# First attention: transposed scores on 64-row halves of the array instead of 26-row strips

## The chip, the cores and the metric

The kernel runs on one core of a Trainium2 chip. The metric is the device time of one execution in microseconds (us). The kernel is one launch with no collective; TensorE, VectorE, ScalarE, GpSimd and the DMA queues work on it side by side and meet by semaphores.

## The reference, cut to what matters

The reference is a block of two gated layers, each an attention over a context and a feed-forward part. The change is in the first attention, a differential one with 16 heads of width 8, whose queries and keys are split in two halves of width 4. So there are 32 score maps per batch, 8 batches, 256 queries and 256 keys:

```python
q = decoder_feature @ Wq.T                       # decoder_feature: layernorm of x, [8, 256, 128]
k = encoder_feature @ Wk.T                       # encoder_feature: ctx_1024
v = encoder_feature @ Wv.T
q = q.reshape(b, t, 2 * HEADS, half).transpose(0, 2, 1, 3)      # 32 maps of width 4
k = k.reshape(b, n, 2 * HEADS, half).transpose(0, 2, 1, 3)
v = v.reshape(b, n, HEADS, dh).transpose(0, 2, 1, 3)
att = jax.nn.softmax(jnp.einsum('bhtd,bhnd->bhtn', q, k) * scale, axis=-1)
att = att.reshape(b, HEADS, 2, t, n)
att = att[:, :, 0] - lam * att[:, :, 1]
out = jnp.einsum('bhtn,bhnd->bhtd', att, v)
```

After it come a mixture-of-experts layer with eight experts, a second attention with 16 heads of width 64, and a low-rank mixture at the end. They do not change.

## The kernel before, in words

All eight batches are worked on by one core, in a software pipeline. In the first attention the queries and keys of a batch lie in `qaug[s]` and `kaug[s]`, three slots s that the batches use in turn. The 32 score maps are sorted in 8 groups g of 4 maps r (`ROWT = 4`). Map r owns the 32 partitions from 32 r on, of which 24 hold the products' parts (a width of 4, in six pairs of three bf16 parts each, so that the product is nearly that of float32) and two more hold the negated row maximum in `qaug` and ones in `kaug`. In `kaug[s][:, g, r, :]` only map r's own partitions are filled; everything else in that column block is zero, since `kaug` is cleared once at the start (lines 604 and 1327). In `qaug[s][:, g, :]` all four maps lie one under the other.

Each map is multiplied twice. `score_a` (line 711) computes queries by keys for the row maxima only: VectorE reduces each map in `max_a` (line 1350), `split_max` splits the negated maxima into two bf16 parts, TensorE transposes them (`turn_max`, line 735), ScalarE copies them to `mT` and the SP queue writes them into the two extra rows of `qaug`. `score_b` (line 738) then computes keys by queries, with the maximum already subtracted by those two rows. ScalarE takes the exponential of it into `pexp` (line 1146), and `times_v` (line 758) multiplies `pexp` with the values, 18 columns for each of the four maps of a group, in four column strips of the array.

`score_a` uses 64 partitions of both operands: the upper or lower half of the array. It takes two maps at a time, in the order `HEAD_ORDER = (0, 2, 1, 3)`, so that the two lie in different halves. `score_b` takes the maps in the order 0, 1, 2, 3, two at a time, each on its own 26 partitions from 32 r on (`rows_of`, line 709). For both, a step is four matmuls: two token tiles t by two maps.

The order of TensorE's work is written out by hand. A batch has 16 steps k. In each step TensorE runs `score_b(b, k)`, then `score_a(b + 1, k)`, then the value step `times_v` of three steps ago; at some steps `turn_max` (line 735) or `turn_o` (line 785, the transposes of the finished output) comes in between. The last batch has no `score_a`. `score_a` waits for `a_used` (VectorE has read the bank, three banks in turn), `score_b` for `exp_done` (ScalarE has read the bank, three other banks), `times_v` for the exponentials of its group. On VectorE a step is two row maxima, and once in eight steps `combine` (lines 1371 to 1374) and `split_max` (lines 1359 and 1360). On ScalarE a step is two exponentials, and once in eight steps the copies `copy_max` and `save_o`.

Line numbers are those of the kernel before; in the changed kernel all lines behind line 720 are lower by one. The second attention, which the change leaves alone, has a similar product on 64-partition halves, at line 949.

Of the kernel before, what the change touches and what calls it, by code (L numbers as in the profile page):

```python
# [14 lines left out]
P = 128  # L15
# [11 lines left out]
ROWT, GROUPS = 4, 8  # L27
# [7 lines left out]
KROWS = PAIRS * SUBW  # L35
MROWS = 2
SLOTS = 3
VCOLS = HEADW_A + 1
VPAIR = 2 * VCOLS
LAMBDA_INIT = 0.8  # L40
SCALE_A = SUBW ** -0.5
PRING = 8
A_TILES = ROWT * GROUPS
HEAD_ORDER = (0, 2, 1, 3)
# [100 lines left out]
def build(nc, I, out):  # L145
    with ExitStack() as ctx:
        def sb(name, shape, dt=F32, scope=ctx):
            return scope.enter_context(nc.sbuf_tensor(name, shape, dt))
# [62 lines left out]
        vp = sb("vp", [P, TILES * HEADS_A * VPAIR + VCOLS], F32, attn0)  # L211
        qaug = [sb(f"qaug{i}", [P, GROUPS, SEQ], BF16, attn0) for i in range(SLOTS)]
        kaug = [sb(f"kaug{i}", [P, GROUPS, ROWT, SEQ], BF16, attn0) for i in range(SLOTS)]
# [19 lines left out]
        pexp = [sb(f"pexp{i}", [P, 2, TPB, SEQ], F32, loop_a) for i in range(PRING)]  # L233
# [189 lines left out]
        def max_bank(unit):  # L423

            return BANK_A[unit % len(BANK_A)]

        def head_bank(head):

            return BANK_B[head % len(BANK_B)]
# [239 lines left out]
        def _(pe):  # L669
# [37 lines left out]
                do_job(n)  # L707

            def rows_of(r):
                return slice(P // ROWT * r, P // ROWT * r + KROWS + MROWS)  # L710

            def score_a(b, s, pair):

                g = 2 * pair // ROWT
                unit = b * A_TILES + 2 * pair
                if unit + 1 >= len(BANK_A):
                    pe.wait_ge(a_used, unit + 2 - len(BANK_A))
                for t in range(TPB):
                    for i in range(2):
                        r = HEAD_ORDER[(2 * pair + i) % ROWT]  # L720
                        rows = slice(P // 2 * (r // 2), P // 2 * (r // 2 + 1))
                        mm = nc.tensor.matmul(ps[:, max_bank(unit + i), SEQ * t:SEQ * t + SEQ],  # L722
                                              qaug[s][rows, g, P * t:P * t + P], kaug[s][rows, g, r, :],
                                              start=True, stop=True)
                mm.then_inc(a_full, 2)

# [11 lines left out]
            def score_b(b, s, turn, k):  # L738

                g = k // 2  # L740
                if k == 0:
                    pe.wait_ge(aug_loaded[s], (turn + 1) * (16 * LOADS))
                    pe.wait_ge(m_loaded[s][0], (turn + 1) * (16 * MROWS))
                if k == B_TILES // 2:
                    pe.wait_ge(m_loaded[s][1], (turn + 1) * (16 * MROWS))
                head = 2 * (b * B_TILES + k)
                if head + 1 >= len(BANK_B):
                    pe.wait_ge(exp_done, head + 2 - len(BANK_B))
                for t in range(TPB):
                    for r in range(2):  # L750
                        h4 = 2 * (k % 2) + r
                        mm = nc.tensor.matmul(ps[:, head_bank(head + r), SEQ * t:SEQ * t + SEQ],  # L752
                                              kaug[s][rows_of(h4), g, h4, P * t:P * t + P], qaug[s][rows_of(h4), g, :],
                                              start=True, stop=True)
                mm.then_inc(b_full, 1)

            def times_v(b, h, last):

                g, nt = h // TPB, h % TPB
                q, u = g // 2, g % 2  # L760
                half = q // 2
                if nt == 0:
                    pe.wait_ge(exp_done, 2 * (b * B_TILES + 2 * g + 2))
                if nt == 0 and g % HALF == 0:
                    if b * 2 + half >= 2:
                        pe.wait_ge(o_scaled, b * 2 + half - 1)
                    if half == 0:
                        pe.wait_ge(m_copied, b * 2 + 2)
                    elif not last:
                        pe.wait_ge(m_copied, b * 2 + 3)  # L770
                at = SEQ * (q % 2)
                for r in range(ROWT):
                    head = (b * TPB + nt) * HEADS_A + (GROUPS * r + g) // 2
                    first = head * VPAIR + (0 if u else VCOLS)
                    mm = nc.tensor.matmul(ps[P // ROWT * r:P // ROWT * r + VPAIR, BANK_O[half], at:at + SEQ],  # L775
                                          vp[:, first:first + VPAIR], pexp[(2 * g + r // 2) % PRING][:, r % 2, nt, :],
                                          start=u == 0 and nt == 0, stop=u == 1 and nt == TPB - 1)
                if nt == TPB - 1:
                    mm.then_inc(pv_done, 1)
# [19 lines left out]
            for a in range(A_TILES):  # L799
                if a % 2 == 0:  # L800
                    score_a(0, 0, a // 2)
                if a % 2 == 1 and JOBS_EARLY + a // 2 < len(JOBS):
                    do_job(JOBS_EARLY + a // 2)
                if a == A_TILES // 2 + 3:
                    turn_max(0, 0)
# [4 lines left out]
            def step(b, s, turn, first, last):  # L810
                for k in range(B_TILES):
                    score_b(b, s, turn, k)
                    if not last:
                        if k == 0:
                            pe.wait_ge(aug_loaded[(s + 1) % SLOTS], (turn + (s + 1) // SLOTS + 1) * (16 * LOADS))
                        score_a(b + 1, (s + 1) % SLOTS, k)
                    if k == TURN_LAG:
                        turn_o(b, 0)
                    if k == TURN_LAG - B_TILES // 2 and not first:
                        turn_o(b - 1, 1)  # L820
                    if k >= PV_LAG:
                        times_v(b, k - PV_LAG, last)
                    elif not first:
                        times_v(b - 1, B_TILES - PV_LAG + k, False)
                    if k == MAX_AT[0] and not last:
                        turn_max(b + 1, 0)
                    if k == MAX_AT[1] and not first:
                        turn_max(b, 1)
# [3 lines left out]
            for h in range(B_TILES - PV_LAG, B_TILES):  # L832
                times_v(last_b, h, True)
# [810 lines left out]
```

## Time and profile before

| | us |
|---|---|
| median of 3 runs | 608.02 |
| the three runs | 607.58, 608.02, 610.06 |
| the profiled execution, its own time | 611.53 |
| its span from first to last instruction | 609.5 |
| TensorE busy (matmul) | 518.9 |
| VectorE busy | 442.7 |
| ScalarE busy | 344.2 |
| GpSimd busy | 206.9 |
| mean granted TensorE clock | 0.916 |

The span is divided into stages that have different limits, so the busy times of the whole say little about one of them. The first attention takes the stretch from about 27 to 242 us: up to 56 us the maxima of batch 0, mixed with the projections of all batches; from 56 to about 219 us the steps of batches 0 to 6; then the steps of batch 7. In the names of the profile PE is TensorE's matmul, PEld its weight load, DVE VectorE, ACT ScalarE, POOL GpSimd. A matmul's own duration includes its way through the array, so that four matmuls of 0.27 us each can be done in 0.39 us.

### The profile page before, as it was taken

Reading aid. Unit: us, or ns where it says so; the run is one execution under the profiler, and the core shown is the slowest. Engines: PE = TensorE matmul, PEld = TensorE weight load, DVE = VectorE, ACT = ScalarE, POOL = GpSimd, SP = SyncE. Lnnn points to the kernel's source line nnn. Section 1 sums busy time; section 2 is a strip of 40 time slices with the busy share of each in tenths; the row PEclk is TensorE's granted clock in tenths of the full one; section 3 lists DMA queues with packets and bytes.
Section 4 is the critical chain, followed back from the end, with each engine's and each line's share of the span. In section 5 each row is a group of like instructions: output and inputs, shape, how many; then the busy total and the mean of one; then the engine's idle time right before and its main releaser. Section 6 shows DMA issues by size and latency. Waiting matters only on the chain.

```text
span 609.5 us, 15694 instructions
## 1 busy us (share of the span) xinstructions
PE 518.9 (85%) x6530; PEld 330.6 (54%) x6530; DVE 442.7 (73%) x1006; ACT 344.2 (56%) x623; POOL 206.9 (34%) x171
## 2 busy tenths in 40 slices
PE   4575999999999986727985899999999999998694
PEld 2332233333332322627984478787877787887491
DVE  7586899999999982397756676667676767666534
ACT  2244687888888887310432675656575747564230
POOL 4189001101101111453000266455464646365041
PEclk9888699999999999556997999999999999999957
DMA  6313324263231000800000000000000000000002
GB/s 180 94 44 77 86 62 102 75 197 87 75 84 30 3 3 2 276 0 0 2 2 18 33 3 22 2 18 3 18 3 19 2 2 3 1 2 4 0 1 69
DMA packets 38654, 26.01 MB, mean 43 GB/s; under 512 B 5960, under 2 KB 35512, under 8 KB 38456
## 3 DMA queue, kind: packets, MB, share of 16 engines
q1 hardware_dynamic: 36672, 24.13, 14.3%
q8 instruction: 52, 0.85, 0.6%
q10 hardware_dynamic: 1912, 0.89, 0.6%
q14 instruction: 18, 0.15, 0.1%
HBM read 15.20 MB, written 7.34 MB: 37 GB/s over the span
## 4 chain that ended last, share of the span: by engine, by line
PE 57%; DVE 26%; ACT 9%; issue 4%; POOL 2%; ACTq 1%; DMA 1%; DVEq 0%; POOLq 0%
DVE nmax L1350 10%; PE ps L949 7%; PE ps L929 6%; PE ps L989 5%; ACT pexp L1146 4%; PE ps L722 4%; PE ps L775 3%; PE ps L935 3%; PE ps L752 3%; PE ps L967 2%; DVE onehot L1467 2%; PE ps L968 2%; PE ps L908 2%; PE ps L969 2%; PE ps L980 2%
## 5 line engine op out<-in xcount | busy, mean ns | idle before, releaser
L1350 DVE TENSOR_REDUCE nmax<-ps 128x2 f32<-128x512 f32 x256 | 159.8, 685 | 12.4 <-PE ps L722 10.7
L654 POOL TENSOR_TENSOR pclo<-pclip 128x1024 f16<-128x1024 f32 x64 | 123.9, 1936 | 115.4 <-DVE pclip L1562 115.4
L1146 ACT ACTIVATE pexp<-ps 128x512 f32<-128x512 f32 x256 | 139.2, 597 | 31.2 <-PE ps L752 28.1
L775 PE MATMUL ps<-pexp,vp 128*18 128x256 f32 x1024 | 81.5, 392 | 0.6 <-ACT mT L1089 0.4
L1562 DVE TENSOR_SCALAR pclip<-pclip 128x1024 f32<-128x1024 f32 x64 | 47.7, 746 | 46.4 <-ACT pclip L1249 46.0
L1249 ACT ACTIVATE pclip<-ps 128x1024 f32<-128x1024 f32 x64 | 65.6, 1025 | 15.8 <-PE ps L949 12.7
L967 PE MATMUL ps<-v,pclip 128*128 128x65 f16 x512 | 67.1, 193 | 3.1 <-DVE on L1534 3.1
L968 PE MATMUL ps<-v,pclip 128*128 128x64 f16 x512 | 67.3, 195 | 0.0
L970 PE MATMUL ps<-v,pclo 128*128 128x65 f16 x512 | 67.1, 193 | 0.0
L969 PE MATMUL ps<-v,pclo 128*128 128x64 f16 x512 | 67.0, 192 | 0.0
L722 PE MATMUL ps<-kaug,qaug 64*128 64x256 bf16 x512 | 52.5, 285 | 16.9 <-DVE nmax L1350 12.0
L625 POOL TENSOR_TENSOR od<-ov 128x256 f32<-128x256 f32 x8 | 5.8, 720 | 166.0 <-DVE ov L1374 166.0
L752 PE MATMUL ps<-qaug,kaug 26*128 26x256 bf16 x512 | 51.3, 279 | 7.2 <-ACT pexp L1146 5.0
L967 PEld LDWEIGHTS ps<-v,pclip 128*128 128x128 bf16 x512 | 50.0, 98 | 6.2 <-issue 4.8
L969 PEld LDWEIGHTS ps<-v,pclo 128*128 128x128 f16 x512 | 50.7, 99 | 0.0
L968 PEld LDWEIGHTS ps<-v,pclip 128*128 128x128 bf16 x512 | 50.2, 98 | 0.6
L970 PEld LDWEIGHTS ps<-v,pclo 128*128 128x128 f16 x512 | 49.4, 96 | 0.0
L1231 ACT ACTIVATE v<-ps 128x512 f16<-128x512 f32 x32 | 19.4, 606 | 50.9 <-PE ps L935 50.9
L752 PEld LDWEIGHTS ps<-qaug,kaug 26*128 26x128 bf16 x512 | 14.5, 93 | 59.7 <-ACT pexp L1146 51.6
L1525 DVE TENSOR_TENSOR qk_parts<-ps,qk_parts 128x512 f16<-128x512 f32 x64 | 43.7, 683 | 2.7 <-ACT qk_parts L1229 2.7
L949 PE MATMUL ps<-qk_parts,qk_parts 64*128 64x256 f16 x512 | 45.4, 269 | 0.0
L722 PEld LDWEIGHTS ps<-kaug,qaug 64*128 64x128 bf16 x512 | 14.9, 95 | 50.8 <-DVE nmax L1350 43.4
(237 smaller groups left out, 990.0 us busy)
## 6 DMA issues: line engine op xcount, KB each, us to landing
qk_dram<-parts SPq DMA_DIRECT2D x90, 64.0 KB, 2.1
qaug<-qk_dram SPq DMA_DIRECT2D x32, 96.0 KB
kaug<-qk_dram SPq DMA_DIRECT2D x30, 96.0 KB
w<-in_L_ffn_w SPq DMA_DIRECT2D x1, 2048.0 KB, 8.5
wkv<-in_L_xattn_Wkv SPq DMA_DIRECT2D x1, 1024.0 KB, 5.8
out<-x SPq DMA_DIRECT2D x4, 256.0 KB, 2.4
cx<-in_ctx SPq DMA_DIRECT2D x1, 896.0 KB, 7.8
tok_b<-latT SPq DMA_DIRECT2D x7, 128.0 KB, 2.0
```

What stands on the lines that cost most here:

```text
L654: nc.gpsimd.tensor_tensor(pclo[m % RING_B][:], pclip[m % RING_B][:], clip_hi_of(m), ALU.subtract).then_inc(s_low, 1)
L722: mm = nc.tensor.matmul(ps[:, max_bank(unit + i), SEQ * t:SEQ * t + SEQ], qaug[s][rows, g, P * t:P * t + P], kaug[s][rows, g, r, :], start ...
L752: mm = nc.tensor.matmul(ps[:, head_bank(head + r), SEQ * t:SEQ * t + SEQ], kaug[s][rows_of(h4), g, h4, P * t:P * t + P], qaug[s][rows_of(h ...
L775: mm = nc.tensor.matmul(ps[P // ROWT * r:P // ROWT * r + VPAIR, BANK_O[half], at:at + SEQ], vp[:, first:first + VPAIR], pexp[(2 * g + r // ...
L949: mm = nc.tensor.matmul(ps[:, 2 * (m % 2) + r, SEQ * t:SEQ * t + SEQ], parts_of[a][rows, 1, P * t:P * t + P], parts_of[c][rows, 0, :], sta ...
L967: nc.tensor.matmul(whole, high, v[:, nt, 0:HEADC_B], start=nt == 0, stop=False)
L968: nc.tensor.matmul(width, high, v[:, nt, VLOW_B:VCOLS_B], start=False, stop=False)
L969: nc.tensor.matmul(width, low, v[:, nt, VLOW_B:VCOLS_B], start=False, stop=False)
L970: mm = nc.tensor.matmul(whole, low, v[:, nt, 0:HEADC_B], start=False, stop=nt == TPB - 1)
L1146: nc.scalar.activation(pexp[k % PRING][:, r], ps[:, head_bank(2 * (b * B_TILES + k) + r), :].rearrange("p (n t) -> p n t", n=TPB), ACT.Exp ...
L1249: nc.scalar.activation(pclip[m % RING_B][:], ps[:, 2 * (m % 2):2 * (m % 2) + 2, :].rearrange("p r (n t) -> p r n t", n=TPB), ACT.Exp, scal ...
L1350: nc.vector.tensor_reduce(nmax[g // HALF][:, :, r, g % HALF], ps[:, max_bank(b * A_TILES + a), :].rearrange("p (t n) -> p t n", t=TPB), AX ...
```

## The change

`rows_of` now gives the half of the array in which map r lies, 64 partitions, and both score functions use it. `score_b` takes its maps in `HEAD_ORDER`, so that the two maps of a step are in different halves: maps 0 and 2 in even steps, 1 and 3 in odd ones. The exponentials of a map therefore lie in another slot of `pexp`, and `times_v` looks the slot up by `HEAD_ORDER.index(r)`. The instructions of every engine and queue, their number, their order and the semaphores they wait for are the same as before.

```diff
             def rows_of(r):
-                return slice(P // ROWT * r, P // ROWT * r + KROWS + MROWS)
+                return slice(P // 2 * (r // 2), P // 2 * (r // 2 + 1))
...
                     for i in range(2):
                         r = HEAD_ORDER[(2 * pair + i) % ROWT]
-                        rows = slice(P // 2 * (r // 2), P // 2 * (r // 2 + 1))
                         mm = nc.tensor.matmul(ps[:, max_bank(unit + i), SEQ * t:SEQ * t + SEQ],
-                                              qaug[s][rows, g, P * t:P * t + P], kaug[s][rows, g, r, :],
+                                              qaug[s][rows_of(r), g, P * t:P * t + P], kaug[s][rows_of(r), g, r, :],
                                               start=True, stop=True)
...
                     for r in range(2):
-                        h4 = 2 * (k % 2) + r
+                        h4 = HEAD_ORDER[2 * (k % 2) + r]
                         mm = nc.tensor.matmul(ps[:, head_bank(head + r), SEQ * t:SEQ * t + SEQ],
                                               kaug[s][rows_of(h4), g, h4, P * t:P * t + P], qaug[s][rows_of(h4), g, :],
                                               start=True, stop=True)
...
                     mm = nc.tensor.matmul(ps[P // ROWT * r:P // ROWT * r + VPAIR, BANK_O[half], at:at + SEQ],
-                                          vp[:, first:first + VPAIR], pexp[(2 * g + r // 2) % PRING][:, r % 2, nt, :],
+                                          vp[:, first:first + VPAIR], pexp[(2 * g + HEAD_ORDER.index(r) // 2) % PRING][:, HEAD_ORDER.index(r) % 2, nt, :],
                                           start=u == 0 and nt == 0, stop=u == 1 and nt == TPB - 1)
```

## Rows read from the trace of the kernel before

**Rows 1.** The page, costliest groups: line, engine, operation, tiles, busy and mean ns, idle before.

```profile
L1350 DVE TENSOR_REDUCE nmax<-ps 128x2 f32<-128x512 f32 x256 | 159.8, 685 | 12.4 <-PE ps L722 10.7
L722 PEld LDWEIGHTS ps<-kaug,qaug 64*128 64x128 bf16 x512 | 14.9, 95 | 50.8 <-DVE nmax L1350 43.4
```

**Rows 2.** Windows, loop and last batch: length, busy of PE, PEld, DVE, ACT, POOL; clock.

```profile
72.03:219.60 147.57, 138.73 (x1766) 45.93 (x1761) 144.95 (x278) 122.20 (x238) 11.23 (x30) 1.00 0.28 75
219.60:241.78 22.18, 17.31 (x218) 5.69 (x214) 9.82 (x56) 19.46 (x37) 2.11 (x6) 1.00 0.01 2
```

**Rows 3.** Groups of VectorE in 72.03 to 219.6 us; last column is idle time before.

```profile
L1350 DVE TENSOR_REDUCE nmax<-ps 128x2 f32<-128x512 f32 x210 | 130.5, 685 | 1.0 <-PE ps L722 0.3
...
L1371 DVE RECIPROCAL rs<-ps 128x32 f32<-128x32 f32 x13 | 4.5, 348 | 0.0
```

**Rows 4.** Timeline of a half batch in the loop: start, us taken, engine, line, tiles.

```profile
159.66 0.35 DVE L1371 RECIPROCAL rs<-ps 128x32 f32<-128x32 f32 x1
...
169.56 0.66 PE L785 MATMUL ps<-ident,oT 128*128 128x128 f32 x4
170.14 0.63 PE L775 MATMUL ps<-pexp,vp 128*18 128x256 f32 x8
170.70 0.39 PE L752 MATMUL ps<-qaug,kaug 26*128 26x256 bf16 x4
...
170.88 0.35 DVE L1371 RECIPROCAL rs<-ps 128x32 f32<-128x32 f32 x1
...
171.03 0.39 PE L722 MATMUL ps<-kaug,qaug 64*128 64x256 bf16 x4
...
171.91 0.39 PE L752 MATMUL ps<-qaug,kaug 26*128 26x256 bf16 x4
```

**Rows 5.** Chain of waits in order of time, 163 to 171 us: start, us, what.

```profile
166.34 0.09 PE ps L735 x2
...
168.91 0.39 PE ps L752 x4
...
169.67 1.29 DVE nmax L1350 x2
```

**Rows 6.** Groups of TensorE in 72.03 to 219.6 us: busy us, mean ns.

```profile
L752 PE MATMUL ps<-qaug,kaug 26*128 26x256 bf16 x424 | 41.4, 273 | 1.1
L722 PE MATMUL ps<-kaug,qaug 64*128 64x256 bf16 x416 | 40.7, 274 | 7.7 <-DVE nmax L1350 7.6
```

**Rows 7.** Timeline of TensorE in the second attention, 420 us: line 949.

```profile
420.23 0.38 PE L949 MATMUL ps<-qk_parts,qk_parts 64*128 64x256 f16 x4
420.45 0.27 PE L949 MATMUL ps<-qk_parts 64*128 64x256 f16 x2
```

**Rows 8.** Timeline at half clock, 67 to 72 us, TensorE and VectorE.

```profile
67.23 0.60 PE L752 MATMUL ps<-qaug,kaug 26*128 26x256 bf16 x4
67.77 0.61 PE L722 MATMUL ps<-kaug,qaug 64*128 64x256 bf16 x4
68.31 1.06 PE L775 MATMUL ps<-pexp,vp 128*18 128x256 f32 x8
...
69.30 0.60 PE L752 MATMUL ps<-qaug,kaug 26*128 26x256 bf16 x4
...
70.38 0.96 PE L775 MATMUL ps<-pexp,vp 128*18 128x256 f32 x8
70.49 1.29 DVE L1350 TENSOR_REDUCE nmax<-ps 128x2 f32<-128x512 f32 x2 [0.78 <-PE ps L722]
71.27 0.39 PE L752 MATMUL ps<-qaug,kaug 26*128 26x256 bf16 x4
...
72.03 1.29 DVE L1350 TENSOR_REDUCE nmax<-ps 128x2 f32<-128x512 f32 x2 [0.25 <-PE ps L722]
```

**Rows 9.** Windows at half clock and behind it; columns as in rows 2.

```profile
64.20:71.11 6.91, 6.91 (x58) 1.39 (x56) 4.49 (x8) 3.70 (x7) 0.00 (x0) 0.50 0.34 95
71.11:75.00 3.89, 3.54 (x52) 1.08 (x48) 3.57 (x9) 3.06 (x6) 0.00 (x0) 1.00 0.30 81
```

## The prediction

> **What bounds the kernel now.** I read the costliest groups first, then the windows, then single steps in the timeline and the chain of waits. Of the groups only the first attention touches the edited lines. Its most expensive one is VectorE's row maximum at line 1350, 256 times 0.685 us [rows 1]. The windows cut that attention into a steady loop from 72.0 to 219.6 us and a last batch up to 241.8 us [rows 2]. In the steady loop VectorE is busy 144.95 of 147.57 us, TensorE 138.73 and ScalarE 122.20: VectorE sets the pace, and TensorE is not far behind. The reader should look at what VectorE's idle time consists of. The idle time ahead of the row maximum is 1.0 us in the whole loop [rows 3]; the other 1.6 us (147.57 - 144.95 = 2.62, less 1.0) lie ahead of VectorE's own short chains, which wait for VectorE itself. So even an infinitely fast TensorE could take 1.0 us out of these 147.57.
>
> The loop's period can be read from one reciprocal of `combine` to the next: 159.66 to 170.88 us, 11.22 us for eight steps, 13 such half batches in the loop [rows 4, 3]. TensorE's step, where it waits for nobody, is 170.70 to 171.91 us, 1.21 us from one start of line 752 to the next [rows 4]. Eight of these are 9.68 us; the extra transposes of a half batch add 170.14 - 169.56 = 0.58 (line 785) [rows 4] and 0.09 (line 735) [rows 5], together 10.35 us. TensorE has 0.87 us of slack in each half batch, 0.11 us a step.
>
> **What the change adds, removes and moves.** The order of instructions and their semaphores is the same on all five queues; counts, bytes and DMAs too. What differs is which rows of the array four matmuls of `score_b` use, which heads share a step, and which slot of `pexp` the value matmuls read. The added rows hold zeros in one of the two operands, so no work is added that takes time by rows: a matmul of line 722 with 64 rows takes 274 ns, one of line 752 with 26 rows 273 ns [rows 6]. Term: 0.0 us, bounds 0 and 0.001 us each.
>
> The new head pairs cost nothing. A value step waits for both score steps of its group before and after, so the reordering inside the group (heads 0,2 then 1,3) makes no one later. The wait for the maxima's rows in `score_b` already covers all four heads of a group. Cover: the same `exp_done` count as before.
>
> What may be saved is the seam between line 752 and line 722, which before changes from 32-row tiles to 64-row tiles and afterwards does not. From the first matmul of 752 to the first of 722 are 171.03 - 170.70 = 0.33 us [rows 4]. Where 64-row matmuls follow each other without such a change, in the second attention's line 949, two pairs take 420.45 - 420.23 = 0.22 us, so one pair 0.11 us [rows 7]; the first pair of a group takes about 0.01 more. So 0.23 of the 0.33 is needed and **0.10 us per step** is the seam. The seam is not visible by itself as a drain, so I bound it: 0 (something else fills the same gap) to 0.10 us (all of it goes). I take 0.10, because line 949 is the nearest row: same tile height, same 256 columns, two halves side by side. TensorE thus gets 7 batches x 16 steps x 0.10 = 11 us of free time. The last batch has no line 722, so nothing goes there.
>
> How much of this reaches the end is another question:
>
> *Steady loop.* The remaining waits of VectorE for TensorE are 1.0 us less the 0.25 us at 72.03 [rows 3, 8], so 0.75 us in 13 half batches, 0.06 us each. The chain of waits shows one: TensorE starts line 752 at 168.91, when ScalarE has freed its bank, line 722 comes behind it, and VectorE goes on at 169.67 [rows 5]. One seam of 0.10 lies on that piece and is larger than 0.06, so the wait goes completely: **-0.75 us**. After that VectorE has nobody left to wait for but itself; the rest of the 11 us turns into longer waits of TensorE for `a_used`. Bounds: 0 and -0.75 us.
>
> *The stretch at half clock.* From 64.2 to 71.1 us the granted clock is 0.50, that is 1.2 GHz, and TensorE is busy all 6.91 us; from 71.1 on the clock is 1.0 [rows 9]. Here TensorE is the bound: a step takes 69.30 - 67.23 = 2.07 us, VectorE needs 1.29 for its two maxima and waits 0.78 (one such wait of three stands there) [rows 8]. Line 752 to line 722 is 67.77 - 67.23 = 0.54; the streaming of 0.22 to 0.23 doubles to between 0.44 and 0.46, leaving 0.08 to 0.10 for the seam. Three seams (steps 4 to 6) bring line 775 forward from 70.38 to about 70.08. But the clock rises at 71.1 whatever the kernel's progress is: the value step now runs wholly at half clock and takes 69.30 - 68.31 = 0.99 instead of 71.27 - 70.38 = 0.89, so line 752 moves only from 71.27 to 71.07; its own seam adds some 0.08, less a little of it at half clock. VectorE's wait that ends at 72.03 moves with it: **-0.25 us**. Bounds: 0 and -0.4 us (four seams of 0.10).
>
> *Last batch.* ScalarE is busy 19.46 of 22.18 us [rows 2] and paces it; the lines 752 and 775 alternate and their seam (64 or 32 rows to full height) stays. 0.0 us, moved earlier with the loop's end.
>
> Sum: -0.75 - 0.25 = -1.0 us. The profiled execution took 611.53 us (span 609.5), so 610.5; it stands 3.5 us over the median of 608.02. From the median I forecast **607.0 us**, 0.16% less, which a measurement of this kernel will hardly tell from nothing (about 0.5%, 3.0 us).
>
> **Weighed against a rule.** Inside line 722 and line 949 the weights of the second pair go into the same row halves in which the first pair is still streaming, and the pairs nevertheless follow at 0.11 us [rows 7], against some 95 ns for one load [rows 1]; the loads are hidden. The Trainium skill, "TensorE: Matmul & The Clock Gate", Part 3, "The mechanism", says that weight loads overlap running matmuls only where the row groups differ. By that rule the change would bring line 722's loads into the groups that line 752 occupies, an exposed load would take the seam's place, and the sum would be 0.0 us instead of -1.0. The trace does not agree with the rule as worded there: line 949 shows six pairs on the same halves without such a gap.
>
> **Rivals.**
>
> *Nothing moves, 608.0 us.* The seam is not from the change of tile height, or a weight load of 0.095 us [rows 1] fills it. For it: loads and seam are of one size. Against it: line 949 [rows 7]. Chance 0.12.
>
> *The clock rises earlier, 606.0 to 604.7 us.* TensorE's work in the stretch at half clock changes in kind. Nothing in the rows says that the rise comes earlier, nor that it cannot; it came 6.9 us after TensorE had begun to work without pause [rows 9]. If it came half way, some 3.4 us earlier, 3.4 / 2.07 = 1.65 steps would take VectorE's 1.29 instead of 2.07 [rows 8]: -1.3 us, which with the loop's -0.75 gives 606.0. If it came at 64.2 at once, VectorE's three waits of 0.78 and the 0.25 would go: -2.6, in all 604.7. Chance 0.26, of which 0.12 for the latter.
>
> *The two heads no longer run side by side, slower.* If the pairs of line 752 ran one after the other, a step would lose two more times 0.11 to 0.12 us and gain the seam: +0.13, in eight steps 1.04, and TensorE's half batch would be 10.35 + 1.04 = 11.4 us. The decisive point is the slack of 0.87 us (0.11 us a step): beyond it TensorE replaces VectorE as the pace-setter. Price (11.4 - 11.22) x 13 = 2.3 us, plus in the half-clock stretch, where TensorE is the bound, four steps x 2 x 0.13 = 1.0, so about 611.4 us. Against it: line 722 uses just these halves and four of its matmuls take 0.39 us, as long as four of line 752 [rows 4]. Chance 0.06.
>
> A remainder of 0.06 is for clock edges that fall differently elsewhere, either way.
>
> **How the numbers follow.** The forecast has 0.50 (own range 606.2 to 608.5), the earlier clock 0.26, no effect 0.12, lost concurrency 0.06, the rest 0.06. Faster by over 0.5% are the full earlier rise and a sixth of the rest: 0.13. Slower are lost concurrency and a third of the rest: 0.08. The same is 0.79. The range goes from 604.4, which takes in the full earlier rise, to 609.4, which takes in no effect with the scatter of the runs shown (607.58 to 610.06 before).
>
> **What would show it.** Right: line 722 starts about 0.23 us after line 752 instead of 0.33; VectorE's idle time before line 1350 in the loop falls from 1.0 us to some 0.2, its period from 11.22 to 11.16; TensorE's idle time ahead of line 722 grows; the second batch's maxima start some 0.25 us sooner. Wrong: a period well under 11.16 us, a seam still at 0.33, groups of line 752 longer than 0.39 us, or a half-clock stretch that ends before 71.

## The result and the profile after

The changed kernel takes 606.06 us (median of 20 runs, 604.22 to 609.24), the kernel before, timed beside it, 610.09 us (20 runs, 607.58 to 612.16). The ratio is 0.9946 with a 95% interval of 0.9928 to 0.9964; it is taken over the runs and not from the two medians, which differ by 4.0 us. A second comparison (experiment 10) gave 0.9954 (0.9924 to 0.9984). So the change saves about half a per cent, some 3 us, where I forecast 0.16%, 1.0 us. The measured time lies within the forecast's range, 0.9 us below the forecast 607.0 us; the direction was right and the size was too small by a factor of about three. That 607.0 stands so near is partly luck: I had counted from 608.02 us, the median of three runs, and twenty runs of the kernel before have their median at 610.09.

The profiled execution took 605.34 us (span 603.3) against 611.53 (609.5). This is a larger difference than that of the medians, so the two profiles are compared by stage and not by their totals. The first mark of each stage is a VectorE instruction that stands in the timeline of both:

| stage | before, us | after, us | difference |
|---|---|---|---|
| start to batch 0's first maximum | 28.04 | 27.12 | -0.91 |
| to batch 1's first maximum | 32.02 | 31.97 | -0.05 |
| to batch 1's first split (first CAST) | 13.29 | 11.34 | -1.96 |
| to batch 7's last split: the steady loop | 145.86 | 144.41 | -1.45 |
| to the end of the first attention | 24.30 | 24.33 | +0.02 |
| to the first one-hot of the experts | 22.71 | 20.35 | -2.36 |
| to the first hidden layer | 25.69 | 24.85 | -0.84 |
| all that follows | 317.53 | 318.92 | +1.39 |

The code that the change touches is in the rows 2 to 5 of this table, and the loop is where I expected it to work. First the seam in the loop, in the timeline of TensorE and VectorE after the change (start, us taken, engine, line; compare [rows 4]):

```profile
155.84 0.35 DVE L1370 RECIPROCAL rs<-ps 128x32 f32<-128x32 f32 x1
...
166.78 0.39 PE L751 MATMUL ps<-qaug,kaug 64*128 64x256 bf16 x4
166.95 0.35 DVE L1370 RECIPROCAL rs<-ps 128x32 f32<-128x32 f32 x1
167.01 0.38 PE L721 MATMUL ps<-kaug,qaug 64*128 64x256 bf16 x4
...
167.88 0.28 PE L751 MATMUL ps<-qaug,kaug 64*128 64x256 bf16 x2
```

Line 721 now starts 0.23 us after line 751, where line 722 started 0.33 us after line 752 (at other steps line 721 starts later, because it waits for VectorE). TensorE's step without a wait is 167.88 - 166.78 = 1.10 us instead of 1.21. The half batch takes 166.95 - 155.84 = 11.11 us instead of 11.22. The seam is 0.10 us, as forecast, and the matmuls keep their length. The windows of the same stretch (columns as in [rows 2]), and the group of the maxima between the first and the last CAST alone (as in [rows 3]), before and after:

```profile
66.72:215.20 148.48, 136.69 (x1798) 49.33 (x1793) 145.94 (x282) 124.33 (x242) 11.22 (x30) 1.00 0.30 79
215.20:240.03 24.83, 17.62 (x220) 5.91 (x216) 10.67 (x63) 19.76 (x39) 3.73 (x10) 1.00 0.01 2
```

```profile
L1350 DVE TENSOR_REDUCE nmax<-ps 128x2 f32<-128x512 f32 x208 | 129.2, 685 | 0.8
L1349 DVE TENSOR_REDUCE nmax<-ps 128x2 f32<-128x512 f32 x208 | 127.8, 682 | 0.7
```

Here something does not fit the prediction. The idle time before the maxima should have gone from 1.0 us to about 0.2, with hardly anything left in this part of it; it went from 0.8 to 0.7, and the loop nevertheless gained 1.45 us. VectorE is busy 98% of the stretch in both kernels. What changed is the pace inside the rows of maxima. In the timeline, twelve maxima without another instruction between them, in the kernel before, after the change, and in experiment 4 below, and last a row of four of the changed kernel:

```profile
163.44 7.52 DVE L1350 TENSOR_REDUCE nmax<-ps 128x2 f32<-128x512 f32 x12
```

```profile
159.63 7.41 DVE L1349 TENSOR_REDUCE nmax<-ps 128x2 f32<-128x512 f32 x12
...
167.90 2.48 DVE L1349 TENSOR_REDUCE nmax<-ps 128x2 f32<-128x512 f32 x4
```

```profile
160.48 7.32 DVE L1349 TENSOR_REDUCE nmax<-ps 128x2 f32<-128x512 f32 x12
```

One maximum is reported as 0.68 us long, but in the row of four the next begins (2.48 - 0.68) / 3 = 0.60 us after the one before: neighbours overlap by 0.08 us in the record. Twelve at that pace are 0.68 + 11 x 0.60 = 7.28 us. The kernel before took 0.24 us more, the changed one 0.13, experiment 4 0.04. These are waits for TensorE. A wait shorter than the overlap leaves no gap and so no idle time; a longer one shows only the part beyond it. Over 13 half batches it was some 3.1 us, not 0.75.

Narrow windows of the same rows show where the waits lie, in the kernel before and after the change:

```profile
163.44 3.67 DVE L1350 TENSOR_REDUCE nmax<-ps 128x2 f32<-128x512 f32 x6
167.12 2.49 DVE L1350 TENSOR_REDUCE nmax<-ps 128x2 f32<-128x512 f32 x4
169.67 1.29 DVE L1350 TENSOR_REDUCE nmax<-ps 128x2 f32<-128x512 f32 x2
```

```profile
159.63 6.06 DVE L1349 TENSOR_REDUCE nmax<-ps 128x2 f32<-128x512 f32 x10
165.75 1.29 DVE L1349 TENSOR_REDUCE nmax<-ps 128x2 f32<-128x512 f32 x2
```

Six maxima at 0.60 us would bring the seventh of the kernel before to 163.44 + 6 x 0.60 = 167.03 us; it starts at 167.12, 0.09 us late. The eleventh is 0.14 us late against the tenth, and 0.02 us lie in between. After the change the first ten follow each other without a wait, and the eleventh is still 0.14 us late. The same holds in all 13 half batches of every profile of the two kernels: from the sixth maximum to the seventh 0.68 to 0.69 us before and 0.60 after, from the tenth to the eleventh some 0.74 us before and 0.73 to 0.74 after. So the change did not shorten the wait at the eleventh, which is the one in the chain that the prediction read [rows 5]. It removed the one at the seventh. That one comes from TensorE's own order of work, in the timeline of the kernel before:

```profile
164.18 0.39 PE L722 MATMUL ps<-kaug,qaug 64*128 64x256 bf16 x4 [0.36 <-DVE nmax L1350]
165.39 0.39 PE L722 MATMUL ps<-kaug,qaug 64*128 64x256 bf16 x4
166.15 0.28 PE L735 MATMUL ps<-identb,mpart 128*32 128x128 bf16 x2
166.68 0.39 PE L722 MATMUL ps<-kaug,qaug 64*128 64x256 bf16 x4
```

In a row of maxima VectorE needs 2 x 0.60 = 1.20 us for a step. TensorE's step of 1.21 us (165.39 - 164.18) about kept up, and the step with the two transposes of line 735, 166.68 - 165.39 = 1.29 us, did not. With 0.10 us less per step it does. At the eleventh, line 751 waits for ScalarE, and the saved time only makes this wait longer. In the whole loop TensorE's idle time ahead of this line rose from 1.0 us (73.36 to 219.22 us before) to 2.4 (70.44 to 214.84 us after, columns as in [rows 6]):

```profile
L751 PE MATMUL ps<-qaug,kaug 64*128 64x256 bf16 x416 | 40.8, 274 | 2.4 <-ACT pexp L1145 2.4
```

The stretch at half clock after the change, TensorE and VectorE in the timeline (compare [rows 8]), and its windows (as in [rows 9]):

```profile
64.17 0.61 PE L751 MATMUL ps<-qaug,kaug 64*128 64x256 bf16 x4
64.57 0.63 PE L721 MATMUL ps<-kaug,qaug 64*128 64x256 bf16 x4
...
65.25 1.29 DVE L1349 TENSOR_REDUCE nmax<-ps 128x2 f32<-128x512 f32 x2 [0.66 <-PE ps L721]
...
66.72 3.68 DVE L1349 TENSOR_REDUCE nmax<-ps 128x2 f32<-128x512 f32 x6 [0.18 <-PE ps L721]
```

```profile
59.10:65.95 6.85, 6.23 (x48) 1.52 (x48) 5.86 (x10) 5.02 (x10) 1.69 (x8) 0.50 0.38 89
65.95:70.44 4.49, 4.49 (x68) 1.53 (x64) 4.28 (x8) 3.72 (x7) 0.00 (x0) 1.00 0.36 113
```

In this execution full clock came back 6.85 us after batch 1's first maximum, in the profiled one before it took 71.11 - 60.06 = 11.05 us. The wait of VectorE per step is 0.66 instead of 0.78, and there is one full wait instead of three.

### The profile page after: what moved, and what is told of

Same layout as the page of the kernel before. It is cut to its first block, busy times and chain, and to the rows that moved or that the text cites. A ratio compares the mean times of both kernels' runs of the same rounds, so it can differ in the third digit from the quotient of the medians.

```text
span 603.3 us, 15694 instructions
## 1 busy us (share of the span) xinstructions
PE 509.4 (84%) x6530; PEld 329.1 (55%) x6530; DVE 441.7 (73%) x1006; ACT 344.0 (57%) x623; POOL 206.9 (34%) x171
## 4 chain that ended last, share of the span: by engine, by line
PE 52%; DVE 26%; ACT 11%; issue 5%; POOL 4%; ACTq 1%; DMA 0%; DVEq 0%
DVE nmax L1349 10%; PE ps L948 7%; ACT pexp L1145 6%; PE ps L928 6%; PE ps L988 5%; PE ps L934 3%; PE ps L966 2%; DVE onehot L1466 2%; PE ps L751 2%; PE ps L967 2%; PE ps L907 2%; PE ps L968 2%; PE ps L979 2%; PE ps L969 2%; PE ps L792 2%
## 5 line engine op out<-in xcount | busy, mean ns | idle before, releaser
L751 PE MATMUL ps<-qaug,kaug 64*128 64x256 bf16 x512 | 51.0, 278 | 8.8 <-ACT pexp L1145 7.6
L751 PEld LDWEIGHTS ps<-qaug,kaug 64*128 64x128 bf16 x512 | 14.6, 94 | 60.6 <-ACT pexp L1145 52.5
L721 PEld LDWEIGHTS ps<-kaug,qaug 64*128 64x128 bf16 x512 | 17.3, 95 | 43.1 <-DVE nmax L1349 32.3
```

## The experiments

Lines of the experiments can be shifted by a few against the changed kernel. "Loop" is always the time from batch 1's first CAST to batch 7's last one.

**1. Strips for the transposed scores, new order of maps.** Edit to the changed kernel:

```diff
+            def strip_of(r):
+                return slice(P // ROWT * r, P // ROWT * r + KROWS + MROWS)
...
-                                              kaug[s][rows_of(h4), g, h4, P * t:P * t + P], qaug[s][rows_of(h4), g, :],
+                                              kaug[s][strip_of(h4), g, h4, P * t:P * t + P], qaug[s][strip_of(h4), g, :],
```

> Edit to the changed kernel: score_b goes back to 26 rows per map, but keeps the new order of maps (0 and 2, 1 and 3); score_a stays on 64-row halves. Measured by the stretch from batch 1's first CAST of the maxima to batch 7's last one (145.86 us before, 144.41 after the change). Theory (the seam comes from two neighbouring groups of matmuls having different tile heights): the seam returns, 752-type groups to 722-type groups 0.32 us, the stretch is 145.9 again, total as before, ratio 1.000. Rival (the order of the maps, or the half in which they lie, made the gain): the stretch stays at 144.4 and the total keeps about -0.5%.

Measured: ratio 0.9984 (0.9961 to 1.0006), loop 145.90 us. The seam is back, in the timeline:

```profile
170.48 0.39 PE L754 MATMUL ps<-qaug,kaug 26*128 26x256 bf16 x4
170.80 0.39 PE L724 MATMUL ps<-kaug,qaug 64*128 64x256 bf16 x4
```

In the loop the order of the maps has no share in the gain; its 1.45 us hang on the tile height of line 751 alone. The late seventh maximum is back too, 0.69 us after the sixth.

**2. Strips for both products.** Edit to the changed kernel:

```diff
             def rows_of(r):
-                return slice(P // 2 * (r // 2), P // 2 * (r // 2 + 1))
+                return slice(P // ROWT * r, P // ROWT * r + KROWS + MROWS)
```

> Edit to the changed kernel: both products on 26-row strips, so both have one tile height again, but a low one. Theory (equal height is what counts, not 64 rows): the seam stays away, the stretch from batch 1's first CAST to batch 7's last is 144.4 as in the changed kernel. Rival (the 64 rows themselves count): 145.9. For the stretch at half clock at the start of batch 0's steps: if the earlier rise of the clock after the change came from the taller matmuls, batch 1's first maxima take 13.3 us or more here (13.29 before, 11.34 after); if only from chance, anything between 11.3 and 13.3.

Measured: 666.92 us, ratio 1.0918 (1.0838 to 1.0997), loop 194.73 us. Neither theory expected this. The windows show why (columns as in [rows 2]):

```profile
76.00:158.50 82.50, 82.50 (x662) 27.67 (x654) 56.69 (x104) 46.77 (x89) 3.73 (x10) 0.50 0.22 54
158.50:206.30 47.80, 43.92 (x582) 15.81 (x576) 46.90 (x92) 39.75 (x78) 3.73 (x10) 1.00 0.40 112
```

TensorE was busy for 82.50 of 82.50 us, and the granted clock was 0.50 all that time. From 158.5 to 206.3 us it was 1.00, and in that part the question can be answered, in the timeline of TensorE:

```profile
179.28 0.39 PE L751 MATMUL ps<-qaug,kaug 26*128 26x256 bf16 x4
179.51 0.38 PE L721 MATMUL ps<-kaug,qaug 26*128 26x256 bf16 x4
```

0.23 us from group to group: no seam, with 26 rows as with 64. So equal height is what removes the seam. And the half batch there is 11.1 us, as in the changed kernel. But the kernel with the lower of the two equal heights takes 9% longer, by the clock. The second question of the expectation stays without an answer: batch 1's first maxima took 13.34 us, but the granted clock was 0.50 all through them, and it stayed there.

**3. Two maps in the same half.** Edit to the changed kernel (and the slot of `pexp` in `times_v` as before):

```diff
-                        h4 = HEAD_ORDER[2 * (k % 2) + r]
+                        h4 = 2 * (k % 2) + r
```

> Edit to the changed kernel: 64-row halves, but the maps in the old order 0 and 1, 2 and 3, so that the two of a step lie in the same half and cannot run side by side. Prices the rival of the prediction that ends slower. Theory: a score_b group takes four times 0.11 us one after the other instead of two pairs, the step of TensorE grows by 0.22 us to some 1.33, beyond VectorE's pace, and the stretch from batch 1's first CAST to batch 7's last grows from 144.4 by 13 half batches x some 0.2 to 0.5 us, to 147 to 151. Rival (TensorE's slack swallows it): 144.4 to 145.9.

Measured, in one run: 620.85 us, loop 151.42 us. The loop is just beyond the expected 147 to 151. The stretch before the loop took 14.38 us instead of 11.2 to 12.1, part of it by the clock, which came back only 11.0 us after batch 1's first maximum (13.29 us at 11.1 in the kernel before). The last batch took 2.8 us more than after the change. In the timeline of the last batch:

```profile
233.20 0.61 PE L751 MATMUL ps<-qaug,kaug 64*128 64x256 bf16 x4
233.73 0.63 PE L774 MATMUL ps<-pexp,vp 128*18 128x256 f32 x8
234.49 0.61 PE L751 MATMUL ps<-qaug,kaug 64*128 64x256 bf16 x4
```

A group of four takes 0.61 us instead of 0.39: the four run one after the other, and TensorE now paces the loop (150.15 us busy of 151.42). It is the "slower" rival of the prediction made real. Of the two parts of the change, the new order is thus not worth anything by itself, but the 64 rows cannot do without it.

**4. The copy of the maxima one step earlier.** Edit to the changed kernel:

```diff
-MAX_AT = (10, 2)
+MAX_AT = (9, 1)
```

> Edit to the changed kernel: MAX_AT = (9, 1) instead of (10, 2), so that ScalarE's copy of the turned maxima comes one step earlier and two steps, not one, before its copy of the finished output. Theory (the wait of VectorE that is left in each half batch, 0.13 us, hangs on ScalarE, which is late because two copies follow each other): the left wait shrinks, the stretch from batch 1's first CAST to batch 7's last falls from 144.4 to 142.7 to 143.5. Rival (the wait hangs on the output copy alone, or the earlier transpose makes TensorE wait for the split): 144.4 or more.

Measured: ratio 0.9921 (0.9883 to 0.9959), loop 143.22 us. To see where the wait that was left hung, the chain of waits in order of time after the change:

```profile
161.69 0.98 ACT pexp L1145 x2
162.67 0.33 ACT mT L1088
...
163.47 0.59 ACT pexp L1145
164.06 0.12 ACT oT L1137
...
164.42 0.62 ACT pexp L1145
...
165.09 0.39 PE ps L751 x4
165.49 0.24 PE ps L721 x4
...
165.75 1.29 DVE nmax L1349 x2
```

ScalarE makes two copies, `mT` and `oT`, within two steps, falls behind, frees its bank late, and line 751 and VectorE wait. In experiment 4 the chain of the same half batch stays on VectorE:

```profile
160.56 7.23 DVE nmax L1349 x12
167.79 0.27 DVE rs L1370
```

The loop gained another 1.2 us by this, as expected: the two copies close together cause most of the wait that was left. The edit also moves TensorE's transposes (line 734) one step earlier; that the gain comes from ScalarE's copy and not from them is read from the two chains and not tested apart. In total the kernel cannot be told from the changed one (0.9946).

**5 and 6. Filler matmuls in batch 0's first step, in the changed kernel and in the one before.**

```diff
+                    if first and k == 0:
+                        for _ in range(32):
+                            nc.tensor.transpose(ps[:, BANK_O[1], 0:P], ident[:], ident[:])
```

> Edit to the changed kernel: in batch 0's first step 32 transposes of the identity into an unused bank, where TensorE otherwise waits some 3.8 us for ScalarE; their result is never read. Theory (what the change gained ahead of the loop, batch 1's first maxima in 11.34 instead of 13.29 us, is the clock that comes back earlier, not the seam): if the filler keeps the clock at full, or brings it back before the value steps, these maxima take about 10.2 to 10.6 us and the loop behind them stays at 144.4; the total falls by 0.5 to 1 us more than the change's. Rival (the seam at half clock made that gain): 11.3 us or more also with the clock at full.

> The same filler in the kernel before. With the clock equal in both, theory expects batch 1's first maxima to take about 10.3 to 11.0 us here too, so that before and changed differ by little more than the loop, 145.9 against 144.4 us, and the total stands 1.5 to 2 us above the same filler in the changed kernel. Rival: these maxima still take 12 us or more, 1.5 us longer than in the changed kernel with the filler.

Measured: the changed kernel with filler 605.71 us, ratio 0.9927 (0.9897 to 0.9956); the kernel before with filler 607.95 us, ratio 0.9968 (0.9950 to 0.9987). In both profiles full clock came back at about 60 us, as batch 1's maxima begin. The stretch from batch 1's first maximum to its first CAST (columns as in [rows 2]), changed kernel first:

```profile
59.91:70.65 10.74, 9.85 (x126) 4.13 (x125) 9.75 (x16) 8.73 (x17) 1.69 (x8) 1.00 0.35 92
60.01:70.98 10.97, 10.16 (x123) 4.13 (x125) 9.78 (x16) 8.72 (x17) 1.69 (x8) 0.99 0.38 98
```

It took 10.75 us in the changed kernel, a little more than the 10.2 to 10.6 expected, and 10.97 in the one before, the loops 144.38 and 145.85. With the clock made equal, 0.22 us are left of the 1.96 us ahead of the loop; the 1.7 us besides were clock. The rival (the seam at half clock made that gain) falls. In total the two stand 2.24 us apart (605.71 and 607.95), a little more than the 1.5 to 2 us expected. That the filler makes the changed kernel faster is not shown: the interval of 0.9927 holds the changed kernel's 0.9946.

**7, 8, 10, 11, 12. Further profiled executions of the two kernels.**

> The changed kernel once more, for a second look at where the clock rises in batch 0's steps. If the earlier rise belongs to the change, batch 1's first maxima take 11.3 to 12.2 us again; if it was chance, up to 13. The loop: 144.4.

> The kernel before once more: batch 1's first maxima 13.3 us if the late rise belongs to it, 12 us or less if it was chance. The loop: 145.9.

> The changed kernel unaltered, timed beside the kernel above on the same chip. Theory: of its gain 1.5 us belong to the loop and 0.3 us to the seam in the stretch at half clock; with the clock's rise by chance equal on both sides the ratio is 0.997. Rival (the change brings the clock back earlier, or moves its later changes, as a rule): 0.9946 again. Loop 144.4 us in either case; batch 1's first maxima 11.3 to 12.2 us.

> A third look at the changed kernel's half-clock stretch. If the change brings the rise of the clock forward as a rule, full clock comes again 6.9 to 8.9 us after batch 1's first maximum; if by chance, up to 11 us.

> A third look at the kernel before: 9.1 us or later after batch 1's first maximum if the order of the two kernels is a rule; as early as 7 us if it is chance. Loop 145.9 us.

Experiment 10 measured 606.49 us, ratio 0.9954 (0.9924 to 0.9984). This does not decide its question, since the interval holds the theory's 0.997 as well as the rival's 0.9946. The executions:

| kernel | full clock, us after batch 1's first maximum | to the first CAST, us | loop, us | end of attention to first one-hot, us |
|---|---|---|---|---|
| before, first profile | 11.1 | 13.29 | 145.86 | 22.71 |
| before, experiment 8 | 9.0 | 12.47 | 145.87 | 20.35 |
| before, experiment 12 | 7.0 | 11.61 | 145.85 | 22.71 |
| after, first profile | 6.9 | 11.34 | 144.41 | 20.35 |
| after, experiment 7 | 8.8 | 12.10 | 144.39 | 22.70 |
| after, experiment 10 | 7.0 | 11.40 | 144.44 | 20.29 |
| after, experiment 11 | 6.7 | 11.24 | 144.45 | 20.36 |

The loop repeats to 0.06 us. The clock does not: experiment 12 had it back as early in the kernel before as the changed kernel usually does. Where the rise came at about the same distance, the changed kernel was 0.2 us (7.0 us) or 0.4 us (9.0 and 8.8 us) shorter. The waits of VectorE for the maxima at half clock show the seam step by step, before (experiment 8) and after (experiment 7):

```profile
65.33 1.29 DVE L1350 TENSOR_REDUCE nmax<-ps 128x2 f32<-128x512 f32 x2 [0.78 <-PE ps L722]
67.40 1.29 DVE L1350 TENSOR_REDUCE nmax<-ps 128x2 f32<-128x512 f32 x2 [0.78 <-PE ps L722]
68.97 2.50 DVE L1350 TENSOR_REDUCE nmax<-ps 128x2 f32<-128x512 f32 x4 [0.28 <-PE ps L722]
```

```profile
65.99 1.29 DVE L1349 TENSOR_REDUCE nmax<-ps 128x2 f32<-128x512 f32 x2 [0.67 <-PE ps L721]
67.94 1.29 DVE L1349 TENSOR_REDUCE nmax<-ps 128x2 f32<-128x512 f32 x2 [0.67 <-PE ps L721]
69.41 2.48 DVE L1349 TENSOR_REDUCE nmax<-ps 128x2 f32<-128x512 f32 x4 [0.18 <-PE ps L721]
```

The differences are 0.11, 0.11 and 0.10 us: one seam each time (the last wait already lies at the rise of the clock).

The last column has two values, 20.3 and 22.7 us, and both occur in both kernels. Where it is 20.3 us, there is a short spell of full clock among half clock; where it is 22.7 us, there is none. The windows of the changed kernel's first profile and of the one before (its middle part only, without such a spell):

```profile
240.03:246.85 6.82, 4.10 (x16) 2.86 (x16) 5.34 (x31) 2.10 (x4) 0.94 (x1) 0.50 0.94 295
246.85:250.27 3.42, 2.73 (x25) 2.63 (x24) 0.00 (x0) 2.28 (x4) 3.34 (x2) 1.00 1.06 320
250.27:277.57 27.30, 13.03 (x46) 10.88 (x47) 22.67 (x30) 1.79 (x3) 15.85 (x6) 0.50 0.15 40
```

```profile
241.78:286.15 44.37, 24.42 (x93) 20.89 (x94) 29.89 (x67) 6.44 (x13) 21.76 (x12) 0.50 0.31 95
```

**9. Copy and filler together.** The changed kernel with the edits of 4 and 5.

> The changed kernel with both MAX_AT = (9, 1) and the 32 filler transposes. Theory (three independent pieces: the seam -1.5 us in the loop, ScalarE's copies -1.2 us in the loop, the clock in batch 0's first steps some -2 us): batch 1's first maxima 10.7 us, loop 143.2 us, total 0.990 to 0.993 of before. Rival (the pieces overlap, or the clock elsewhere eats them): 0.994 or more.

Measured: 606.30 us, ratio 0.9941 (0.9922 to 0.9960), timed together with experiment 10. The stretch before the loop took 10.74 us and the loop 143.21, so both pieces add up where they work. The total does not show it: it cannot be told from the changed kernel's 0.9954, and misses the expected 0.990 to 0.993. In its profile the stage behind the attention took 22.71 us, in experiment 10 20.29: in that execution, what was gained ahead was given back to the clock later. No version is shown to beat the changed kernel in total.

## Why the prediction was right or wrong, step by step

*The seam* (0.10 us per step, from line 949 as a model): right. 0.33 became 0.23 us, and experiments 1 and 2 show that unequal tile height is its cause.

*No cost of rows and new order*: right. Matmuls of line 751 and 721 stay at 0.39 us a group, and experiment 1 gives the order no effect.

*Steady loop, -0.75 us*: this is the step that failed, in its size and in the wait that it named. Right was that VectorE paces the loop, that it waits for TensorE, and that the seam can shorten these waits. The loop gained 1.45 us. I took the column of idle time before line 1350, 1.0 us, for all the waiting there was ("the remaining waits of VectorE for TensorE are 1.0 us less the 0.25 us"; "even an infinitely fast TensorE could take 1.0 us"). That column counts gaps between the end of one instruction and the start of the next. Since neighbouring maxima overlap by 0.08 us in the record, waits up to that length were not in it; by starts they were 3.1 us. And "the wait goes completely" is wrong: the wait in the chain, at line 752 behind ScalarE, is still there, 0.14 us by starts in each half batch, because ScalarE's two copies hold line 751 up. Experiment 4 took most of that away. What went is a wait that I had not seen, 0.09 us at the seventh maximum of a row behind the transposes of line 735, with 0.02 us beside it. I had spread TensorE's slack evenly over the steps ("0.11 us a step"), but most of it lies where VectorE does other work than maxima, and inside a row of maxima there was none. That a term for another wait came out at about half of the gain is luck.

*Half-clock stretch, -0.25 us*: right where the clock rises at about the same place, -0.2 to -0.4 us (experiments 7, 8, 10, 12). The premise that the clock rises at 71.1 us did not hold: in the kernel before alone the rise came 11.1, 9.0 and 7.0 us after batch 1's first maximum. With the filler, where hardly any half clock is left, 0.22 us remain.

*The rival of the earlier clock*: its price was about right, -1.3 us for a rise 3.4 us earlier. A rise 4.2 us earlier made some 1.7 of the 1.96 us in the first profiles. That it belongs to the change is not shown: over these executions the stretch took 12.46 us before (three) and 11.52 after (four), but experiment 12 lies among the latter.

*The rule on weight loads*: by this rule the change would have gained nothing. The loads of line 721 go to the halves on which line 751 still streams, and the groups follow at 0.23 us all the same; experiment 2 says the same for the low strips. The trace decides against the rule as the list in the Trainium skill, "TensorE: Matmul & The Clock Gate", Part 3, "The mechanism", words it, with "only when row_grp differs". The same section of the Trainium skill also lets loads into a background weight buffer go ahead, which the trace does not contradict.

*The rival that ends slower*: did not occur, and was priced too low. I gave 611.4 us; made real in experiment 3 it took 620.85. I had charged only the loop beyond the slack and the half-clock stretch (+3.4 us against the kernel before); the loop alone lost 5.6 us and the last batch, which I held to be paced by ScalarE, 2.9 us. This is one run.

*The signs*: the seam of 0.23 us came as written. The idle time did not fall to 0.2 us, and two of the signs of being wrong came true: the period is 11.11 and not 11.16 us, and the half-clock stretch ended before 71 us.

*The sum*: the two terms measured -1.45 and some -0.3 us, together -1.7 or -1.8 us of the -3.3 us (interval -4.4 to -2.2) of the timed runs. What makes up the rest stays open. The clock's changes ahead of the loop and behind the attention are the candidates: each is worth about 2 us in a single execution, and the first fell in favour of the changed kernel on average. Three and four executions are too few to say whether as a rule. With the filler in both kernels, which makes the first of these changes equal, the difference is 2.24 us by the medians, nearer to the two terms; the runs of each scatter by 2 to 3 us, so this is a hint and no proof.

## What to carry to other kernels

Where TensorE goes from one group of matmuls to the next and the height of the tiles changes, look at the distance of their starts: here 0.10 us each time, and making the heights equal by taking in more rows, with zeros in one of the two operands, cost nothing. When an engine looks saturated, count its waits by the distance between starts of equal instructions, not by idle time, since records that overlap hide waits shorter than the overlap. Do not spread an engine's slack over its steps: look for the step with the most work, here the one with the transposes of line 735. A saving on an engine that does not set the pace is worth only what it removes from the one that does; look at who else (here ScalarE, with two copies close together) is on the same piece.

## What the runs showed of the hardware

With both products on 26-row strips TensorE was busy for 82.5 us without a gap at a granted clock of 0.50 (experiment 2), while the kernels with 64-row halves, in one product or in both, had full clock over the whole loop. I had not expected that a TensorE busy without a gap could stay at 1.2 GHz for so long; that execution took 9% longer, far more than the seam is worth. What sets the clock beyond these rows no run here shows. Against experiment 2, the kernel before, with one product on 64 rows, loses far less by its seam than the low strips lose by the clock.
